# Latent attention's score products on both halves of the array's rows, its C products on both halves of its columns, in a four-layer network kernel

## What was changed

- KVT, the keys in transposed form, is held twice, on partitions 0 to 63 and 64 to 127; its rotated copy and its table are also loaded for 128 partitions, and roped there.
- QT holds half of the heads on the lower 64 partitions and half on the upper. In a step of the scores one product takes the lower partitions and one the upper, each into a PSUM bank of its own as before.
- The C products write head pairs to PSUM partitions 0 to 63 and 64 to 127, alternating between them, and the copy to QT takes 128 partitions and half of the columns. In layer 3 two copies of 64 partitions become one of 128.
- The order of the heads in the output weights follows.
- Eight products of zeros are added in layer 1, six behind the first scores and two behind the last C products.

```diff
@@ Context.rope
-        jobs = [(g.KVT[:, :, :], g.rT[:, :, :], g.tT[:, 0:1, :].to_broadcast([DC, BT, LC]), g.tT[:, 1:2, :].to_broadcast([DC, BT, LC])),
+        jobs = [(g.KVT[:, :, :], g.rT[:, :, :], g.tT[:, 0:1, :].to_broadcast([P, BT, LC]), g.tT[:, 1:2, :].to_broadcast([P, BT, LC])),
...
-DOWN_AT = [4 * (2 * (n // 8) + n % 2) + (n // 2) % 4 for n in range(MH)]
@@ LatentAttention.tensor, c_products
-            for n in range(4):
-                at = (4 * q + n) * DC
-                mm = accumulate(pe, g.PS[0:DC, 5 + 2 * (q % 2), n * P:(n + 1) * P],
-                                [(self.Cm[:, half, at:at + DC], g.rt[:, q % 2, 2 * half, n * P:(n + 1) * P])
-                                 for half in range(2)])
+            for n in range(0, 4, 2):
+                for half in range(2):
+                    for r in range(2):
+                        at = (4 * q + n + r) * DC
+                        mm = pe.matmul(g.PS[r * DC:(r + 1) * DC, 5 + 2 * (q % 2), n // 2 * P:(n // 2 + 1) * P],
+                                       self.Cm[:, half, at:at + DC], g.rt[:, q % 2, 2 * half, (n + r) * P:(n + r + 1) * P],
+                                       start=(half == 0), stop=(half == 1))
             mm.then_inc(s["cq"], 1)
@@ scores
             for r in range(2):
-                h = 4 * (2 * gp + r)
-                mm = pe.matmul(g.PS[:, 2 * (w % 2) + r, 0:LC], g.QT[:, b, h:h + 4, :].rearrange("d n s -> d (n s)"),
-                               g.KVT[:, b, :], start=True, stop=True)
+                at = slice(r * DC, (r + 1) * DC)
+                mm = pe.matmul(g.PS[:, 2 * (w % 2) + r, 0:LC], g.QT[at, b, 4 * gp:4 * gp + 4, :].rearrange("d n s -> d (n s)"),
+                               g.KVT[at, b, :], start=True, stop=True)
             mm.then_inc(s["sc"], 1)
@@ layer 1's order
             c_products(2)
             scores(0)
+            g.warm(pe, 6, 4)
             c_products(3)
+            g.warm(pe, 2, 4)
@@ LatentAttention.scalar, layer 1
-                a.activation(g.QT[:, :, 4 * q:4 * q + 4, :].rearrange("d b n s -> d n b s"),
-                             g.PS[0:DC, 5 + 2 * (q % 2), :].rearrange("d (n b s) -> d n b s", n=4, b=BT),
+                a.activation(g.QT[:, :, 2 * q:2 * q + 2, :].rearrange("d b n s -> d n b s"),
+                             g.PS[:, 5 + 2 * (q % 2), 0:2 * P].rearrange("d (n b s) -> d n b s", n=2, b=BT),
                              ACT.Copy).then_inc(s["qt"], 1)
@@ layer 3
-                for r in range(2):
-                    ins = a.activation(g.QT[:, :, 8 * k + r:8 * k + 8:2, :].rearrange("d b n s -> d n b s"),
-                                       g.PS[r * DC:(r + 1) * DC, 4 + k, :].rearrange("d (n b s) -> d n b s", n=4, b=BT),
-                                       ACT.Copy)
-                ins.then_inc(s["qt"], 1)
+                a.activation(g.QT[:, :, 4 * k:4 * k + 4, :].rearrange("d b n s -> d n b s"),
+                             g.PS[:, 4 + k, :].rearrange("d (n b s) -> d n b s", n=4, b=BT), ACT.Copy).then_inc(s["qt"], 1)
@@ tiles and inputs
-    g.KVT, g.KVK, g.KVL = g.sb("KVT", [DC, BT, LC]), g.sb("KVK", [P, BT, 2, DC]), g.sb("KVL", [P, BT, DC])
+    g.KVT, g.KVK, g.KVL = g.sb("KVT", [P, BT, LC]), g.sb("KVK", [P, BT, 2, DC]), g.sb("KVL", [P, BT, DC])
-        g.rT, g.tT = g.scratch("kv_rT", [DC, BT, LC]), g.scratch("kv_tabT", [DC, 2, LC])
+        g.rT, g.tT = g.scratch("kv_rT", [P, BT, LC]), g.scratch("kv_tabT", [P, 2, LC])
-            g.QT, g.Pr = g.scratch("la_QT", [DC, BT, MH, S]), g.scratch("la_P", [P, 2, 2, LC])
+            g.QT, g.Pr = g.scratch("la_QT", [P, BT, MH // 2, S]), g.scratch("la_P", [P, 2, 2, LC])
-    return {"tabT": np.stack([cos.T, sin.T], axis=1),
+    return {"tabT": np.tile(np.stack([cos.T, sin.T], axis=1), (2, 1, 1)),
-        out["kvT" + s] = x.transpose(2, 0, 1)
+        out["kvT" + s] = np.tile(x.transpose(2, 0, 1), (2, 1, 1))
-            np.concatenate([i[l + "w_kc_kv"][DOWN_AT], wo[DOWN_AT]], axis=2))
+            np.concatenate([i[l + "w_kc_kv"], wo], axis=2))
```

## The computation

```python
x = x + _L1_xattn_ref(_layernorm(x), ctx_512, ...)      # and _L3_xattn_ref

q_hk = (hidden_q @ Wq.T).reshape(Bv, Sv, H, K)
q_big = jnp.einsum('bshk,hkq->bshq', q_hk, w_kc_q)
q_big = _apply_rope(q_big, sin_q[None, :, None, :], cos_q[None, :, None, :])   # layer 1 only
kv_r = _apply_rope(kv_c, sin_k[None], cos_k[None])
q_r = jnp.einsum('bshq,hqr->bhsr', q_big, W_qr)
k_r = jnp.einsum('bld,hdr->bhlr', kv_r, W_kr)
scores = jnp.einsum('bhsr,bhlr->bhsl', q_r, k_r)
attn = jax.nn.softmax(scores, axis=-1)
ctx_c = jnp.einsum('bhsl,bld->bhsd', attn, kv_r)
ctx_lat = jnp.einsum('bhsd,hkd->bhsk', ctx_c, w_kc_kv)
ctx = ctx_lat.transpose(0, 2, 1, 3).reshape(Bv, Sv, H * K)
return ctx @ Wo.T
```

## The kernel as it stood

| | |
|---|---|
| time, median of 3 runs | 402.29 us (399.15 to 403.59) |
| the profiled execution's own time | 402.99 us |
| its span, slowest core | 400.8 us |
| spans of the 8 cores | 393.1 to 400.8 us |
| granted TensorE clock, mean of a core | 0.859 to 0.891 |
| TensorE products busy | 337.2 us (84% of the span) |
| VectorE, ScalarE, GpSimd busy | 154.7, 137.1, 42.0 us |
| score products (L834) busy | 18.1 us, 64 passes |
| loads | 51.50 MB, mean 128 GB/s |
| chain that ended last | TensorE 68%, VectorE 11%, ScalarE 7%, DMA 6% |

### One profiled run, no edit

One profiled execution on the slowest core, in us unless ns is written; L12 is line 12 of the kernel. 1 busy time (PEld: TensorE's weight loads), 2 busy tenths in 40 slices (PEclk: granted clock), 3 DMA queues, 4 the chain that ended last, 5 costly groups with the idle time before them and its releaser, 6 DMA issues.

```text
span 400.8 us, 5130 instructions; the slowest of 8 cores (393.1 to 400.8 us)
## 1 busy us (share of the span) xinstructions
PE 337.2 (84%) x1915; PEld 240.5 (60%) x1915; DVE 154.7 (39%) x339; ACT 137.1 (34%) x368; POOL 42.0 (10%) x49
## 2 busy tenths in 40 slices
PE   2978499989899979779999988888999999967532
PEld 2556268689677634544565756755777877845311
DVE  3720932236444255413142112237851104424345
ACT  1106544411465254312442323333223436510211
POOL 2049950000000110000000000110000000010010
PEclk9978658869999959967999999999999979995955
DMA  6972348947000289403877895304899200000000
GB/s 162 162 217 69 93 124 238 287 121 187 0 2 0 74 263 290 163 1 104 226 249 262 259 276 171 141 2 128 220 286 283 64 0 2 0 0 2 0 0 13
DMA packets 27039, 51.50 MB, mean 128 GB/s; under 512 B 4454, under 2 KB 16456, under 8 KB 26504
## 3 DMA queue, kind: packets, MB, share of 16 engines
q1 hardware_dynamic: 27016, 51.19, 44.5%
HBM read 51.04 MB, written 0.13 MB: 128 GB/s over the span
## 4 chain that ended last, share of the span: by engine, by line
PE 68%; DVE 11%; ACT 7%; DMA 6%; SPq 4%; issue 3%; POOL 1%; POOLq 0%; DVEq 0%; ACTq 0%
PE PS L395 30%; PE PS L1205 5%; DMA f0row<-in_f0row 4%; PE PS L834 3%; SPq L77 3%; PE PS L730 3%; PE PS L727 3%; PE PS L809 2%; DMA ring_wide<-in_x3wide 2%; PE PS L737 2%; PE PS L869 2%; PE PS L903 2%; PE PS L544 2%; PE PS L1078 1%; ACT x_D L750 1%
## 5 line engine op out<-in xcount | busy, mean ns | idle before, releaser
L395 PE MATMUL PS<-ring_stream,xnT 128*128 128x352 f32 (+1 forms) x136 | 54.3, 543 | 0.0
L395 PEld LDWEIGHTS PS<-ring_stream,xnT 128*128 128x128 f32 x136 | 26.3, 197 | 19.6 <-issue 13.3
L123 POOL TENSOR_TENSOR ln_rstd<-ln_var_eps,consts 128x1 f32<-128x1 f32 x13 | 7.2, 550 | 294.6 <-DVE ln_var_eps L113 294.6
L750 ACT ACTIVATE x_D<-PS 64x128 f32<-64x128 f32 x64 | 17.4, 271 | 40.0 <-PE PS L737 23.1
L1205 PE MATMUL PS<-ring_stream,at_PT 128*128 128x256 f32 (+1 forms) x118 | 28.0, 379 | 0.0
L1322 DVE SCALAR_TENSOR_TENSOR f_h<-PS,f_p,f_sg 128x176 f32<-128x176 f32 (+1 forms) x24 | 11.7, 515 | 33.3 <-PE PS L395 33.1
L1001 DVE TENSOR_REDUCE la_nmx<-PS 128x2 f32<-128x514 f32 x16 | 10.9, 682 | 31.9 <-PE PS L834 31.9
L1205 PEld LDWEIGHTS PS<-ring_stream,at_PT 128*128 128x128 f32 (+1 forms) x118 | 21.3, 190 | 2.3
L1241 ACT ACTIVATE f_sg<-PS 128x352 f32<-128x352 f32 (+1 forms) x17 | 9.0, 527 | 32.4 <-PE PS L395 28.6
L730 PE MATMUL PS<-ring_fold 64*96 64x64 f32 x128 | 20.0, 283 | 0.0
L951 ACT ACTIVATE la_P<-PS,la_nmx 128x257 f32<-128x257 f32 x32 | 14.9, 471 | 12.7 <-DVE la_nmx L1001 12.7
(11 more groups left out here) (308 smaller groups left out, 610.1 us busy)
## 6 DMA issues: line engine op xcount, KB each, us to landing
ring_stream<-in_f1stream SPq DMA_DIRECT2D x24, 512.0 KB, 5.6
ring_stream<-in_f2stream SPq DMA_DIRECT2D x18, 352.0 KB, 5.7
ring_stream<-in_x1wide SPq DMA_DIRECT2D x8, 448.0 KB, 8.7
ring_stream<-in_f2stream SPq DMA_DIRECT2D x9, 384.0 KB, 6.1
ring_fold<-in_x1down SPq DMA_DIRECT2D x16, 160.0 KB, 3.3
ring_fold<-in_x3down SPq DMA_DIRECT2D x16, 160.0 KB, 5.5
ring_stream<-in_f0stream SPq DMA_DIRECT2D x4, 512.0 KB, 7.5
ring_wide<-in_x3wide SPq DMA_DIRECT2D x16, 128.0 KB, 4.1
```

The costliest lines, as they stand in the source:

```text
L395: mm = pe.matmul(out, lhsT, rhs, start=(n == 0), stop=(n == len(pairs) - 1))
L750: a.activation(self.Dm[at:at + DC, new // 2, h * P:(h + 1) * P], ps[h * DC:(h + 1) * DC, self.AT_D:self.AT_D + P], ACT.Copy)
```

## A guess before measuring

The prediction took TensorE to bound the kernel where the change acts. Score steps (5.5 us) and C products (1.5 us) gain 7.0 us, the loads cost 3.4: 402.3 - 7.0 + 3.4 = 398.7 us, range 393.5 to 403.5.

## On the chip

Faster: a run takes 1.5% less time than it did.

The changed kernel takes 395.98 us (median of 4 runs), the kernel before 402.94 us. The ratio is 0.9845, with a 95% interval of 0.9809 to 0.9881: about 6.2 us faster. In a second session on the chip the ratio was 0.981 (0.975 to 0.987).

A forecast was written before the change was run, and what follows sets the result against it.

The forecast's parts named there:

- Row halves overlap as column halves already did in the trace: Layer 1's latent attention loop: score products on both row halves run side by side, four passes from 1.06 to 0.56 us.
- Softmax then stands close behind, so that a step of the loop gains 0.42 us: Score loops: ScalarE and VectorE cut 0.5 us saved a step to 0.42; 13 steps in layers 1 and 3 give 5.5 us.
- Sixteen C passes take 1.48 us, three groups on the path, 1.5 us in all: C products: sixteen passes go from 1.98 to 1.48 us with fixed costs; three of four groups on the path, 1.5 us.
- The doubled loads delay the start by 3.0 to 4.1 us, all of it on the path: Start: 0.66 MB more, queued ahead of f0row at 162 to 217 GB/s, delays it and waiting TensorE 3.0 to 4.1 us.
- The zero products cost nothing: Added zero products: they fall where TensorE waits for VectorE, so they cost nothing.

## Review

### Why the time fell by 1.6%: right mechanism, three of the terms mis-sized

The main cause is that pairs of 64-wide products run side by side. With all score products put back on the lower 64 rows, and layer 3's query copy in two parts as before, the kernel took 400.8 us, 0.9936 of the time before (interval 0.989 to 0.998), and the changed kernel in the same session 396.5 us, 0.981 (0.975 to 0.987): the row halves are worth 1.3%, about 5 us. With the C products put back on the lower 64 columns it took 0.9905, against 0.9845 for the changed kernel: 0.6% by the ratios, whose intervals overlap, and 2.5 to 2.7 us by the traces, core against core at the same granted clock. Against that stand the loads, whose doubling alone made the kernel before 0.54% slower (interval 0.2 to 0.9%).

A good part of this gain is kept only by the eight zero products: without them, and with both kinds of pairs, the kernel took 0.992 (0.988 to 0.996) of the time before, so about half of the 1.55% was left (the two intervals just meet; the traces show 1.8 us of the 3).

The Trainium skill, page "TensorEngine Tiling (Array Packing)", section "Key Properties", states that different tiles of the array can load weights and multiply in parallel; this case's traces agree, with four score passes in 0.63 us instead of 1.06.

Step by step:

- *Row halves overlap as column halves already did in the trace.* Right. The prediction took four score passes from 1.06 us down to 0.56; it became 0.63.
- *Softmax then stands close behind, so that a step of the loop gains 0.42 us.* Right in kind, too small a discount. Two steps of layer 1 took 5.20 us before and 4.70 after, 0.25 us a step. The stretch from first scores to output products lost 2.2 us in layer 1 and 2.6 us in layer 3, 4.8 together where 5.5 was forecast for the score steps alone. By the trace VectorE is the reason, not by its load but by its order; no run moved its work. In the changed kernel:

```profile
117.07 0.43 DVE L1015 TENSOR_TENSOR kvr<-PS,kvr 128x256 f32<-128x256 f32 x1 [1.14 <-PE PS L395]
...
117.53 0.43 DVE L1019 TENSOR_TENSOR kvr<-kvr,la_ri 128x256 f32<-128x256 f32 x1
...
117.87 0.42 DVE L1006 TENSOR_TENSOR kvr<-KVL,la_P 128x256 f32<-128x256 f32 x1
...
118.21 0.17 DVE L1009 RECIPROCAL la_ri<-la_sum 128x4 f32<-128x4 f32 x1
118.29 0.66 DVE L999 TENSOR_REDUCE la_nmx<-PS 128x2 f32<-128x514 f32 x1
...
118.99 0.48 ACT L949 ACTIVATE la_P<-PS,la_nmx 128x257 f32<-128x257 f32 x1 [1.51 <-DVE la_nmx L999]
```

  The scores whose maxima L999 takes were issued at 116.89 us and their four passes take 0.6 us, but VectorE first finishes the sequence before (L1015, L1019) and multiplies the last key (L1006, L1009), so that it comes to the maxima 0.8 us after the scores are done, and ScalarE idles for 1.51 us. TensorE, which needs these exponentials next, then waits 0.18 us once in two steps. The kernel before has the same order in every second step, but there the scores, issued at 115.88 us, took 1.06 us, so VectorE came to the maxima (L1001) only some 0.3 us after them, and TensorE had no such wait:

```profile
117.29 0.66 DVE L1001 TENSOR_REDUCE la_nmx<-PS 128x2 f32<-128x514 f32 x1
```

  The Trainium skill, same page, section "PSUM Bottleneck", says that tiling speeds up TensorE but not the evacuation of PSUM. The trace agrees: the maxima, read from PSUM, take 0.66 us before and after.
- *Sixteen C passes take 1.48 us, three groups on the path, 1.5 us in all.* Mis-sized. The group behind the wait took 1.09 us instead of 1.98, a factor of 0.55, much as for the products of 512 columns (1.01 us for four passes against 1.91, 0.53); the groups in the middle take 1.02 us. The prediction added a fixed cost to short passes, which was not there. Three groups lie before the first scores, and three times 0.89 us are the 2.7 us that the stretch in front of them lost on cores at the same clock (19.5 to 16.8 us). With the C products on the lower columns again, and all else as changed, it was 19.5 us again.
- *The doubled loads delay the start by 3.0 to 4.1 us, all of it on the path.* The largest miss. With only the loads of the kernel before doubled, its first f0 product came 1.3 us later as a mean of the cores (25.8 to 27.1 us), in the changed kernel 1.6 us. Two readings failed, and both came from the slowest core alone. The rate: 162 GB/s in the slice of 10 to 20 us, where six of the eight cores moved 233 to 260 GB/s; at 250 GB/s, 0.66 MB are 2.6 us. And the path: that core waited 1.8 us for f0row, but two of the eight did not wait for it at all and two more under 1 us, so that part of the delay fell into slack. How much of the difference each explains is not settled, since the first f0 product comes anywhere from 24.2 to 26.9 us on the cores of one execution.
- *The zero products cost nothing.* No cost was seen, but they are worth something, which the prediction counted at nothing. Without them the kernel took 0.992 instead of 0.9845. The faster C and score products open a wait of 2.11 us for VectorE, behind which the granted clock falls to 0.50 until about 109 us, and 1.8 us of layer 1's gain are lost. The kernel before had only 0.82 us of idle time there and kept its clock. So the nearness of the forecast is in part luck: its 0.9% fits the kernel without the zero products (0.8%) better than the one it was made for.

The sum, 402.3 - 7.0 + 3.4 = 398.7 us, came out 2.7 us above the measured 396.0 because the gain of the C products was set too low (1.5 instead of about 2.7) and the price of the loads too high (3.4 instead of 1 to 2), while the gain of the loops was set somewhat too high (5.5 instead of 4.8). The last stretch, 0.9 us longer in both profiles of the changed kernel, holds no more work: on cores with the same granted clock (0.91 in its first 20 us) it took 46.4 us before and 46.0 after, but fewer cores had that clock. Why is open.

### What to carry to other kernels

When a product uses 64 rows or 64 columns of the array, a second one on the other half adds little time: 1.98 us became 1.09 for halves of the columns and 1.06 became 0.63 for halves of the rows, the rows at the price of a second copy of the streamed operand. Then look at what stands in order behind it: layer 1's loop kept only 0.25 of the 0.43 us a step, by the trace because VectorE took the maxima last, and a shortened engine waits longer for others, which can cost the clock. Read a transfer rate, and whether a wait exists, from all the cores and not from the slowest one alone; and compare a stretch between two runs on cores that had the same granted clock in it.

### What the runs showed of the hardware that was not expected

- After a wait of 2.11 us with almost no products, TensorE's granted clock fell to its lower level for about 6 us; with six zero products of 512 columns in bf16 (1.47 us) in the same place it stayed at 1.00.
- The lower level can hold through a busy stretch. With the score products one after the other and layer 3's query copy in one part the kernel took 416.5 us: three of the eight cores of one execution fell to 0.50 in layer 3's loop, one of them from 331 to 357 us with TensorE busy for all of it; the other five ran the loop at 1.00 behind the same wait of 0.97 us. The copy in two parts, which shifts the start (waits of 0.22 and 0.48 us for one of 0.97), went with 1.00 on all cores, and with the row halves all kept it too, although the wait was 1.09 us. What decides between the two was not settled.
- Cores that do the same work receive different rates at the start: 163 to 260 GB/s from 10 to 20 us of their spans.
- The same last stretch of the program took 46.0 to 46.5, 47.8 to 47.9 or 48.4 to 48.5 us, by the granted clock of its first 20 us: 0.91, 0.83 or 0.74 on all 16 cores of the two profiles, before and changed.
